# A two-layer graph network: the second stage gets a new order, and SyncE's transfers become tokens of it

### What is the reference?

```python
h = relu(layernorm(x))
x = x + concat_r(mean over the edges of relation r into a node of (h @ Ws[r] + bs[r])[src])   # 4 blocks of 32 columns
h = relu(layernorm(x))
def rgcn(x, weight, comp, root, bias):
    W = einsum('rb,bio->rio', comp, weight)              # 16 relations from 8 bases
    m = (x @ W[et])[src] / count(relation, dst)
    return segment_sum(m, dst) + x @ root + bias
for l in (1, 2):
    h = leaky(layernorm(rgcn(h, ...l)) * g_l + b_l)      # slope 0.1
return x + h
```

### What does the change do?

`ORDER_A` is a new permutation of the same steps, with eight tokens S added for SyncE: S0 the loads of edge data, S1 the store of `ye`, S2 the store of `x1e`, S3 the store of source rows, S4 and S4' each item's next load and its store, S5 the store of `ne2`, S6 the store of `fo`. SyncE walks `ORDER_A` as the other engines do. Its sequence was S0 S1 S2 S3 S4 S5 S6 S4'; in the new string it is S1 S0 S2 S3 S4 S5 S4' S6. In the new string L6 (PE) stands ahead of L5 (DVE), and PE's wait for L5 is on a counted register with the same values.

```diff
--- before.py
+++ after.py
@@ -341,9 +341,9 @@
             return [(x[0], int(x[1:].rstrip("'")), int(x[-1] == "'")) for x in text.split()]
 
         ORDER_P = steps_in("C0 X0 Z0 X1 C1 Z1 C2 Y0 Z2 C3 X2 Y1 Y2 Z3 X3 Z4 Z5 Y3 Y4 X4 X5 C4 Z6 Y5 X6")
-        ORDER_A = steps_in("G0 E0 Z0 X0 Y0 L0 X1 E1 Z1 Z2 Y1 X2 Y2 Z3 G1 Y3 Z4 X3 E2 Y4 E3 Z5 X4 G2 "
-                           "I0 X5 Z6 Y5 X6 I1 G3 E4 Z0' Z1' L5 Z2' Y0' E5 X0' L6 G4 Z3' E6 X1' Y1' G5 X2' "
-                           "Z4' X3' Y2' G6 Y3' Z5' X4' L7 E7 G7 Y4' E8 X5' Y5' Z6' X6'")
+        ORDER_A = steps_in("E0 S1 S0 Z2 X0 G0 Z0 E1 X1 Y0 Z1 L6 Y2 Z3 X3 S2 L5 L0 Y3 Z5 S3 X2 Y1 E3 E2 Z4 S4 X4 S5 I0 "
+                           "X5 G1 Y5 Z0' X6 E4 Y4 Z6 Z2' X0' G2 Y0' E5 Z1' Y1' E6 S4' G4 G3 X2' Y2' Z5' Z3' X1' I1 "
+                           "G5 Z4' S6 X4' G6 E7 X3' Z6' Y4' Y3' E8 Y5' X5' X6' G7 L7")
         ORDER_B = steps_in("X0 Z0 N0 N1 X1 Z1 U0 U1 M0 Y0 M1 Z2 U2 M2 M3 U3 Y1 M4 U4 M5 M6 I0 M7 Y2 X2 M8 Z3 X3 "
                            "U5 Y3 Z4 Y4 X4 M9 U6 M10 X5 Z5 U7 Y5 M11 Z6 X6")
         ORDER_C = steps_in("M0 M1 U0 U1 M2 M3 U2 U3 M4 U4 M5 M6 U5 M7 U6 U7 M8 U8 N0 N1 M9 U9 N2 M10 M11")
@@ -426,24 +426,28 @@
             store_sources(0, 0, 0)
 
             def pass_a(i, k, q):
-                (last, _, _), (last1, _, _) = steps_a(i, k, q)
-                if type(i) is not int or i < NG - 2:
-                    sp.wait_ge(dve_const, 1)
-                    sp.wait_ge(cont_ready, i + 1)
-                    load_edges(i + 2, q)
-                sp.wait_ge(s_yn, i + 1)
-                sp.dma_start(rows_of(tab2, E, i), ye[:, :, :]).then_inc(st_zs, 16)
-                sp.wait_ge(t_x1[q], k + 1)
-                sp.dma_start(rows_of(x1_dram, 0, i), x1e[:, :, :]).then_inc(st_x1, 16)
-                if not is_last(i):
-                    store_sources(*ahead(i, k, q))
-                store_out(last)
-                sp.wait_ge(t_norm, i + 1)
-                sp.dma_start(rows_of(tab1, 0, i), ne2[:, :, :]).then_inc(st_nt, 16)
-                sp.wait_ge(dve_const, 1)
-                sp.wait_ge(t_h, i + 1)
-                sp.dma_start(grp(own1_dram, i, GE), fo[:, :]).then_inc(st_h, 16)
-                store_out(last1)
+                for kind, j, sub in ORDER_A:
+                    if (kind, j) == ("S", 0) and (type(i) is not int or i < NG - 2):
+                        sp.wait_ge(dve_const, 1)
+                        sp.wait_ge(cont_ready, i + 1)
+                        load_edges(i + 2, q)
+                    elif (kind, j) == ("S", 1):
+                        sp.wait_ge(s_yn, i + 1)
+                        sp.dma_start(rows_of(tab2, E, i), ye[:, :, :]).then_inc(st_zs, 16)
+                    elif (kind, j) == ("S", 2):
+                        sp.wait_ge(t_x1[q], k + 1)
+                        sp.dma_start(rows_of(x1_dram, 0, i), x1e[:, :, :]).then_inc(st_x1, 16)
+                    elif (kind, j) == ("S", 3) and not is_last(i):
+                        store_sources(*ahead(i, k, q))
+                    elif (kind, j) == ("S", 4):
+                        store_out(steps_a(i, k, q)[sub][0])
+                    elif (kind, j) == ("S", 5):
+                        sp.wait_ge(t_norm, i + 1)
+                        sp.dma_start(rows_of(tab1, 0, i), ne2[:, :, :]).then_inc(st_nt, 16)
+                    elif (kind, j) == ("S", 6):
+                        sp.wait_ge(dve_const, 1)
+                        sp.wait_ge(t_h, i + 1)
+                        sp.dma_start(grp(own1_dram, i, GE), fo[:, :]).then_inc(st_h, 16)
 
             each_group(sp, pass_a, 3)
 
@@ -982,9 +986,10 @@
                         reuse(pe, t_h, i)
                         turn_rows(E3, ne2).then_inc(t_hT, 1)
                     elif (kind, j) == ("L", 6):
+                        copied = counted(pe, pe_reg)
                         pe.wait_ge(dve_const, 1)
                         reuse(pe, coef_ready, i)
-                        pe.wait_ge(coef_now, n)
+                        pe.wait_ge(coef_now, copied)
                         turned = hot_bank[0:48, :].bitcast(BF16)
                         for t_ in range(TG):
                             t = nc.tensor.transpose(turned[:, t_ * 128:t_ * 128 + P], coef3g[:, t_, :], identb[0:P, 0:P])
```

### What did one profiled run look like?

The page is one execution under the profiler, slowest core; times in us unless marked ns, Lnnn a source line. Parts: engine busy times, 40 slices in busy tenths (PEclk is TensorE's granted clock), DMA queues, the critical chain, the costliest instruction groups (busy, mean ns, idle before and its releaser), DMA issues.

```text
span 1754.3 us, 27335 instructions
## 1 busy us (share of the span) xinstructions
PE 1363.2 (78%) x6282; PEld 853.2 (49%) x6282; DVE 1254.6 (72%) x3418; ACT 946.1 (54%) x3701; POOL 930.1 (53%) x892
## 2 busy tenths in 40 slices
PE   1666677377777777777769999999995988888985
PEld 1656566366666666666634554555542333333332
DVE  5777777677888888777747878878773565656664
ACT  1666666388888888888835555555551111221111
POOL 7554544666667766766332323223203466566664
PEclk9888888588888888888879999999996899999998
DMA  4345443355555555555322323233222122222221
GB/s 107 74 92 97 88 92 79 76 149 150 152 151 153 150 152 151 150 151 150 118 75 82 99 84 99 86 91 98 85 75 71 52 60 63 63 68 67 52 68 40
DMA packets 182962, 173.73 MB, mean 99 GB/s; under 512 B 45477, under 2 KB 150416, under 8 KB 182914
## 3 DMA queue, kind: packets, MB, share of 16 engines
q1 hardware_dynamic: 136514, 140.98, 28.1%
q0 software_dynamic: 46400, 32.22, 8.7%
HBM read 96.00 MB, written 77.05 MB: 99 GB/s over the span
## 4 chain that ended last, share of the span: by engine, by line
PE 44%; DVE 17%; issue 12%; ACT 11%; DMA 8%; POOL 4%; SPq 3%; DVEq 1%; POOLq 0%; ACTq 0%
PE bank L1015 18%; PE bank L874 7%; PE bank L890 6%; PE bank L1018 5%; DMA et5b<-in_et 5%; PE bank L879 4%; ACT sq_d L717 3%; DMA gat<-tab,nowidx 3%; POOL out L683 2%; ACT ne L726 2%; ACT nd L726 2%; POOL gat L652 2%; DVE st_d L1123 2%; ACT fd L738 2%; PE bank L884 1%
## 5 line engine op out<-in xcount | busy, mean ns | idle before, releaser
L1015 PE MATMUL bank<-scaled,wt 128*128 128x500 f32 x800 | 427.1, 627 | 17.0 <-DVE scaled L1349 17.0
L874 PE MATMUL bank<-ident,nd 125*128 125x125 f32 x1200 | 235.4, 332 | 198.3 <-DVE nd L1144 177.4
L534 POOL DMA_INDIRECT gat<-in_x,nowidx x200 | 255.3, 1276 | 137.4 <-DVE x1e L1311 84.8
L1349 DVE TENSOR_TENSOR scaled<-fe,bank 128x500 f32<-128x500 f32 x400 | 259.6, 670 | 75.1 <-PE bank L1018 60.3
L652 POOL DMA_INDIRECT gat<-tab,nowidx x200 | 243.8, 1219 | 91.9 <-issue 47.0
L874 PEld LDWEIGHTS bank<-ident,nd 125*128 125x128 f32 x1200 | 162.8, 169 | 249.3 <-DVE nd L1144 135.4
L717 ACT ACTIVATE sq_d<-bank 125x128 bf16<-125x128 f32 x800 | 208.5, 274 | 136.4 <-PE bank L890 136.4
L726 ACT ACTIVATE nd<-xin,mv_d 125x128 f32<-125x128 f32 x400 | 163.9, 482 | 107.0 <-DVE mv_d L1139 107.0
L738 ACT ACTIVATE fd<-bank,ln 128x500 f32<-128x500 f32 x200 | 151.8, 759 | 74.6 <-PE bank L874 72.8
L1149 DVE SCALAR_TENSOR_TENSOR zd<-fd 128x500 f32<-128x500 f32 x200 | 135.0, 675 | 73.4 <-ACT fd L738 72.8
L683 POOL DMA_INDIRECT out<-x1b,nowout x100 | 121.7, 1217 | 116.0 <-issue 109.7
(11 more groups left out here) (153 smaller groups left out, 2439.1 us busy)
## 6 DMA issues: line engine op xcount, KB each, us to landing
xin<-in_x SPq DMA_DIRECT2D x100, 250.0 KB
out<-outr SPq DMA_DIRECT2D x100, 250.0 KB
tab<-ne SPq DMA_DIRECT2D x50, 250.0 KB
tab<-ye SPq DMA_DIRECT2D x50, 250.0 KB
own_dram<-fo SPq DMA_DIRECT2D x50, 250.0 KB, 2.4
own<-own_dram SPq DMA_DIRECT2D x50, 250.0 KB, 5.5
dstb<-in_dst_ext SPq DMA_DIRECT2D x25, 250.5 KB, 4.4
et5b<-in_et SPq DMA_DIRECT2D x25, 250.0 KB, 8.9
```

Of the source, the lines that this page charges most:

```text
L534: pool.indirect_dma_start(out=gat[:, q, j, :], out_offset=None, in_=x, in_offset=bass.IndirectOffsetOnAxis(ap=nowidx[:, q, j:j + 1], axis= ...
L874: t = nc.tensor.transpose(b[:, j * P:(j + 1) * P], rows[:, j, :], ident[0:P, 0:P])
L1015: nc.tensor.matmul(E1[:, 0:GE], wt[:, l, 1 + b, :], scaled[:, b % NS, :], start=(b == 0), stop=(b == B1 - 1)).then_inc(m_mm, 1)
L1349: v.tensor_tensor(scaled[:, b % NS, :], fe[:, q, :], coef_bank[b % NQ][:, 0:GE], ALU.mult).then_inc(m_sc, 1)
```

### What were the times without the change?

| what | value |
|---|---|
| time, median of 3 | 1764.05 us |
| lowest and highest | 1756.74 and 1766.07 us |
| the profiled execution's own time | 1756.17 us |
| its span | 1754.3 us |
| PE busy, whole span | 1363.2 us (78%) |
| DVE busy, whole span | 1254.6 us (72%) |
| ACT busy, whole span | 946.1 us (54%) |
| POOL busy, whole span | 930.1 us (53%) |
| mean granted TensorE clock | 0.882 of full speed |

### What was expected?

The prediction took ACT to bound stage A most closely, with 25 passes of about 22.2 us. Saving 1.0 us in each gave 25 us less, 1739 us, with a range of 1706 to 1771 us.

### Did it help?

Change in run time: +1.8%.

| | before | changed |
|---|---|---|
| time, median of 4 | 1760.39 us | 1791.91 us |
| lowest and highest | 1755.15 and 1766.07 us | 1789.22 and 1796.82 us |
| ratio, 95% interval | | 1.0182 [1.0137, 1.0226] |

The kernel became slower by 1.8%, 31.5 us by the medians; 1739 us had been forecast, in a range of 1706 to 1771.

The account below looks back on a forecast made before the run.

Parts of the forecast that it names:

- ACT bounds the stage: Stage A: ACT, busy 18.5 us of a 22.2 us pass, bounds it most closely, ahead of DVE at 17.4.
- ACT's two waits for PE: Stage A: nearly all of ACT's idle time, 3.0 us a pass, before Z3 and before Z0' and Y0'.
- SyncE's two swaps lie off the path: Stage A, SyncE's order: both swaps were held to be off the path, as no engine's long wait names a transfer.
- DVE starts the next pass earlier: Stage A, DVE: Z6' ahead of Y4' and G0 behind X0 start the pass about 1 us earlier against ACT.
- ACT's first wait: Stage A: ACT's 1.71 us before Z3, from DVE reaching Z1 late; 1.0 us a pass counted as saved.
- the second, of which nothing was expected: Stage A: ACT's wait before Z0' and Y0', hanging on Y4, Y5 and X6; nothing counted as saved.
- The way to the slower side: Stage A: slow PE makes next Z0 wait for Y5', then DVE's Z1; 0.5 us a pass, 1776 us; slower 0.17.

### Why was the prediction wrong?

**The cause of the 31.5 us** is two things together. SyncE's two loads of edge data moved behind the store of `ye`, which waits for the middle of the pass, and so into the burst of transfers ahead of the load of `xin`, the rows of a later item of the dense path. And the new compute order wants that load's landing 1.2 to 1.6 us earlier than the old one, counted from Z6, the step of DVE that frees the buffer, to X0, the step of DVE that reads the new rows. X0 then waits 2.5 us a pass, and the pass goes from 22.19 to 23.49 us, 25 times. Shown by runs: with only the loads put first again the kernel took 1771.49 us, a ratio to the kernel before of 1.0009 [0.9984, 1.0035] against 1.0182 [1.0137, 1.0226]; another pair that differs in this alone lies 27 us apart (1798.49 and 1771.13 us); with stage A's loads of `xin` cut from 250 to 32 KB (16 of 125 partitions filled, the rest left out) the changed kernel took 1749.78 us, a ratio of 0.9900 [0.9866, 0.9933]. Neither half does it alone: SyncE's new sequence with the old compute order took 1771.02 us, 1.0018 [0.9995, 1.0041], and the new compute order with SyncE's old sequence 1771.13 us, 1.0016 [0.9998, 1.0035].

**ACT bounds the stage, and its waits for PE are what can be won: this fits the kernel before, but no run shows it by itself.** Cutting the loads of `xin` left the kernel before at 1764.63 us, ratio 0.9984 [0.9963, 1.0005], so no landing of `xin` set its pass. With the same cut in both kernels ACT's two waits for PE came down from (29.7 + 23.8)/18.1 = 3.0 to (25.4 + 15.1)/18.6 = 2.2 us a pass, and the pass by 0.64 us with them. In the changed kernel ACT is no longer held up by PE alone: it waits 24.2/17 = 1.4 us a pass for DVE's statistics behind X0, which it didn't before.

**"SyncE's two swaps lie off the path, since no engine's long wait names a transfer": this is the step that failed.** That no wait is listed says that each transfer lands in time, not by how much. The room that was left could have been bounded from the trace of the kernel before: X0 came 13.8 us after Z6 had freed the buffer, and of these 3.8 us passed until SyncE began to issue the load, because the store of source rows stood ahead of it, which waited for ACT and then took 2.7 us to issue in the pass shown. That left 10 us, against the 9.7 us from issue to landing that the changed kernel shows. One of the swaps does lie off the path: with the store of `fo` put back ahead of the second item's load the kernel took 1798.49 us, a ratio of 1.0168 [1.0144, 1.0191], as slow as the changed one. The other doesn't.

**DVE starts the next pass earlier, and so 1.0 us a pass of ACT's first wait is saved: a gain is there, but smaller, in good part elsewhere, and its own cause of harm.** Where `xin` hardly holds the stage up (its loads cut in both kernels) the new compute order gives 22.14 - 21.50 = 0.64 us a pass, 1764.63 - 1749.78 = 15 us, not 25. ACT's first wait, which was to fall by 1.0 us, fell from 29.7/18.1 = 1.6 to 25.4/18.6 = 1.4 us, and the second, of which nothing was expected, from 23.8/18.1 = 1.3 to 15.1/18.6 = 0.8 us. One reason can be read from the new string: the mean G0, 0.7 us on DVE, went behind X0 but still stands ahead of Z1, the step of DVE that the forecast had ACT's first wait hang on. Its move brings X0 forward, and with it the want of `xin`, and not Z1. Some 0.8 us a pass of waiting for even the small load remained, so the order alone may be worth more than 0.64 us; no run shows how much. With full loads none of it reaches the time: an engine that gets to X0 earlier wants its data earlier, and with the loads of edge data first it still waited 1.4 us a pass.

**The way to the slower side** was named as a wait of ACT's Z0, the squares at the start of a pass, for PE's last products Y5', 0.5 us a pass, 1776 us. The time went to that side, but not that way: ACT's waits for PE before squares fell from 24.1/18 = 1.3 to 11.6/17 = 0.7 us a pass.

By ratio to the kernel before on the same chip: 0.9900 with the new compute order and small `xin` loads; 1.0009 with full loads and the edge data first; 1.0182 with the edge data late. What remains open is why the issue of the store of source rows and of `xin`'s load takes as long as it does, and whether `xin`'s load ahead of the store of source rows would free the gain; neither was tried.

### What carries over to other kernels?

Before an order is changed, list for each transfer how long it has between the step that frees its buffer and the step that reads it, and what is issued between them; a transfer that nobody waits for can be a microsecond from being waited for. In an in-order transfer queue, what needs no waiting goes ahead of what waits, so that it fills the hole and doesn't stand before something urgent. The Trainium skill, in "DMA: Bandwidth & Descriptors", section "Rules for kernel authors", says to issue a transfer early and wait on its semaphore late. This case agrees: the loads of edge data issued late cost 27 us (1798.49 against 1771.13 us), though the transfer that was then waited for was another one behind them.

### What did the runs show of the hardware?

- An issue on SyncE is not always short, and the number of transfers just ahead doesn't decide it alone. In the pass of the changed kernel shown above, the first issue after the pause took 0.28 us, the store of `x1e`, with three transfers of 250 KB ahead of it within 2.2 us, 0.32 us, the store of source rows right behind it 2.15 us, `xin`'s load 4.33 us and the next store again 0.32 us. On average the issue of `xin`'s load took 4.0 us, of 9.7 us from its start to the end of the wait. "DMA: Bandwidth & Descriptors" of the Trainium skill, section "Issuing engines are not separate DMA queues", calls this time usually small relative to the transfer; here the trace doesn't agree, and the measurement decides.
- A load can be late while the DMA engines are busy half of the time. The changed kernel, while `xin`'s load of 584.87 was under way (the last two columns are the share of the DMA engines and GB/s):

```profile
586.00:588.00 2.00, 2.00 (x13) 1.46 (x13) 1.62 (x7) 2.00 (x6) 1.70 (x2) 1.00 0.47 136
588.00:590.00 2.00, 0.95 (x10) 0.76 (x8) 1.96 (x3) 2.00 (x6) 1.70 (x2) 1.00 0.45 111
```

  The kernel before reached 257 GB/s at a share of 0.94 from 561 to 563 us, just after the loads of edge data had been issued. What slows the later load isn't shown.
- Making a transfer small doesn't make it early: 32 KB in place of 250 KB still left DVE waiting 15.1 us over 400 us of the trace, with the same transfers ahead in SyncE's queue. The Trainium skill, on the same page, section "Queues, rings and completion order", says that each DMA engine consumes descriptors in ring order, which fits.
- TensorE's granted clock in stage A rose while the stage got slower. From 400 to 800 us, first before, then changed:

```profile
400.00:800.00 400.00, 290.81 (x1712) 242.38 (x1712) 317.88 (x1153) 342.31 (x1335) 280.27 (x272) 0.81 0.52 151
```

```profile
400.00:800.00 400.00, 268.88 (x1631) 219.17 (x1632) 309.56 (x1095) 325.40 (x1266) 264.74 (x257) 0.85 0.50 143
```

PE did less, 268.9 us against 290.8, at a mean of 0.85 of full speed against 0.81. All engines are a little less busy in the same 400 us, and the transfers go at 143 GB/s against 151: on the mean of the stage nothing was loaded more than before, each engine waited more.
